# Four graph layers on eight cores: last pair's layer 3 graph by graph, mask spread ahead of the first product, new order on every engine

## The edit

Layer 3 of the last pair is done one graph at a time: `THIRD` replaces `BACK` for layers 2 and 3's norms, layer 3's products and the stores, and graph 15 has banks of its own. For the last group ScalarE takes the relu, and VectorE's residual multiplies by the degree factor and adds in one instruction. GpSimd's norm function is split into the power (`root`) and the shift (`shift_mean`), and the shift is left out where VectorE applies the norm. `w0` leads the SyncE queue, the mask row leads the ScalarE queue, and `matrices` goes ahead of the last part of group 0. The lists of calls of all four engines are new. Cut to its core:

```diff
+RELU_LAST = [12, 14, 15]
+THIRD = [(0, 4), (4, 8), (8, 12), (12, 14), (14, 15), (15, 16)]
         def turn_bank(a):
-            return ps_1 if a == LAST[0] else ps_3
+            return {14: ps_1, 15: ps_r}.get(a, ps_3)
         def bank3(a):
-            return ps_0 if a == LAST[0] else ps_n if a >= GRAPHS - Q else ps_3
+            return {12: ps_n, 14: ps_0, 15: ps_z}.get(a, ps_3)
+        def by_vector(i, a):
+            return a < Q if i < 2 else i == 3 and a == GRAPHS - 1
         # SyncE
+            sp.dma_start(w0[:, :], w0_d).then_inc(s_w0, 16)
             load_part(0, XT, ADJ)
             load_part(0, X, X)
+            sp.dma_start(matrices[:, 0:4 * P], matrices_d[:, 0:4 * P]).then_inc(s_matrices, 16)
             load_part(0, ADJT, ADJT)
-            sp.dma_start(matrices[:, 0:4 * P], matrices_d[:, 0:4 * P]).then_inc(s_matrices, 16)
...
-            for a, b in BACK:
+            for a, b in THIRD:
                 g = a // Q
-                sp.wait_ge(*((s_x4_last, b - a) if (a, b) == LAST else (s_x4, b)))
+                sp.wait_ge(*((s_x4_last, 1) if by_vector(3, a) else (s_x4, b)))
         # TensorE, first and last calls of the list
-            interp(0, 2); interp(2, 4); scores(0, 2); spread_mask(0); scores(2, 4); spread_mask(1); turn_prob(0, 2)
-            spread_mask(2); attend(0, 2); turn_prob(2, 4); spread_rows(); attend(2, 4); spread_mask(3); aggregate(0, 2)
-            aggregate(2, 4); weigh1(0, 2); weigh1(2, 4); interp(4, 8); scores(4, 8); centred_weights(); turn_x2(0)
+            spread_mask(0); spread_mask(1); interp(0, 2); interp(2, 4); scores(0, 2); scores(2, 4); turn_prob(0, 2)
+            attend(0, 2); turn_prob(2, 4); attend(2, 4); centred_weights(); spread_rows(); spread_mask(2)
+            spread_mask(3); aggregate(0, 2); aggregate(2, 4); weigh1(0, 2); weigh1(2, 4); interp(4, 8); scores(4, 8)
...
-            pass_messages(3); weigh3(8, 12); gates_x(12, 14); gates_nmp(12, 14); aggregate3(8, 12); gates_conv(12, 14)
-            gates_x(14, 16); gates_nmp(14, 16); gates_conv(14, 16); turn_y(12, 14); weigh3(12, 14); turn_y(14, 16)
-            weigh3(14, 16); aggregate3(12, 14); aggregate3(14, 16)
+            taps(3, 20, 26); weigh3(8, 12); pass_messages(3); gates_x(12, 14); aggregate3(8, 12); gates_x(14, 16)
+            gates_nmp(12, 14); gates_conv(12, 14); gates_nmp(14, 16); gates_conv(14, 16); weigh3(12, 14); turn_y(12, 14)
+            turn_y(14, 15); turn_y(15, 16); weigh3(14, 15); weigh3(15, 16); aggregate3(12, 14); aggregate3(14, 15)
+            aggregate3(15, 16)
         # ScalarE
-                act.dma_start(w0[:, :], w0_d).then_inc(s_w0, 16)
                 act.dma_start(mask_row, mask_d).then_inc(s_mask_in, 16)
+            def relu_last(a, b):
+                act.wait_ge(s_out3ps, third(b))
+                free(act, s_x4, b - Q)
+                act.activation(res3[:, cols(a, b)], bank3(a)[:, cols(a, b)], ACT.Relu).then_inc(s_relu_last, 1)
...
-            fetch(); take_inter(0, 2); take_mask(0); take_inter(2, 4); exps(0, 2); take_probT(0, 2); exps(2, 4)
-            take_probT(2, 4); take_mask(1); take_mask(2); take_rows(); high_parts(CONV1); high_parts(EVEN_A)
-            take_mask(3); high_parts(EVEN_B); take_agg(0, 2); take_agg(2, 4); take_inter(4, 8); high_parts(ODD_A)
+            fetch(); take_mask(0); take_mask(1); take_inter(0, 2); take_inter(2, 4); exps(0, 2); take_probT(0, 2)
+            exps(2, 4); take_probT(2, 4); take_mask(2); take_mask(3); high_parts(CONV1); high_parts(EVEN_A); take_rows()
+            take_agg(0, 2); take_agg(2, 4); high_parts(EVEN_B); high_parts(ODD_A); high_parts(ODD_B); take_inter(4, 8)
...
-            norm3(4, 8); gate_r(12, 14); gate_z(12, 14); take_gh(14, 16); gate_n(12, 14); gate_r(14, 16); gate_z(14, 16)
-            gate_n(14, 16); norm3(8, 12); norm2(12, 14); norm2(14, 16); norm3(12, 14)
+            take_gh(14, 16); gate_z(12, 14); gate_r(12, 14); gate_r(14, 16); gate_n(12, 14); gate_z(14, 16)
+            gate_n(14, 16); norm3(8, 12); norm2(12, 14); relu_last(12, 14); norm2(14, 15); relu_last(14, 15)
+            norm2(15, 16); relu_last(15, 16); norm3(12, 14); norm3(14, 15)
         # VectorE
             def residual3(a, b):
-                dve.wait_ge(s_relu3, back(b))
                 dve.wait_ge(s_x3, b)
+                if a in RELU_LAST:
+                    dve.wait_ge(s_relu_last, RELU_LAST.index(a) + 1)
+                    for q in range(a, b):
+                        ins = dve.scalar_tensor_tensor(out=col(res3, q), in0=col(res3, q), scalar=dm[:, q:q + 1], in1=col(x3, q),
+                                                       op0=ALU.mult, op1=ALU.add)
+                    ins.then_inc(s_res3, 1)
+                    return
...
-            conv_low(3); relu3(8, 12); reset_gate(12, 14); keep(12, 14); moments3(8, 12); update(12, 14)
-            reset_gate(14, 16); keep(14, 16); update(14, 16); moments(3, 8, 12); moments2(12, 14); moments2(14, 16)
-            moments(2, 12, 14); moments(2, 14, 16); scale_lin3(12, 14); scale_lin3(14, 16); relu3(12, 14)
-            residual3(12, 14); relu3(14, 16); moments3(12, 14); residual3(14, 16); moments3(14, 16); moments(3, 12, 14)
-            moments(3, 14, 16); norm3(14, 16)
+            conv_even(3); low_nmp(3); conv_low(3); relu3(8, 12); moments3(8, 12); moments(3, 8, 12); keep(12, 14)
+            reset_gate(12, 14); reset_gate(14, 16); update(12, 14); keep(14, 16); update(14, 16); moments2(12, 14)
+            moments2(14, 15); moments2(15, 16); moments(2, 12, 14); moments(2, 14, 15); moments(2, 15, 16)
+            scale_lin3(12, 14); scale_lin3(14, 15); scale_lin3(15, 16); residual3(12, 14); moments3(12, 14)
+            residual3(14, 15); residual3(15, 16); moments3(14, 15); moments3(15, 16); moments(3, 12, 14)
+            moments(3, 14, 15); moments(3, 15, 16); norm3(15, 16)
         # GpSimd
-            def root_norm(i, a, b):
+            def root(i, a, b):
                 ...
                 pool.tensor_tensor(rstd[i][:, c], var[i][:, c], half[:, 0:b - a], ALU.pow).then_inc(s_rstd[i], 1)
+            def shift_mean(i, a, b):
                 ...
                 pool.tensor_scalar(minus_mean[i][:, c], mv[i][:, c, 0], -1.0, 0.0, ALU.mult, ALU.add).then_inc(s_mean[i], 1)
                 pool.wait_ge(s_rstd[i], n)
                 pool.tensor_tensor(shift[i][:, c], minus_mean[i][:, c], rstd[i][:, c], ALU.mult).then_inc(s_shift[i], 1)
...
-            root_norm(3, 4, 8); bias3(12, 14); residual3(8, 12); bias3(14, 16); root_norm(3, 8, 12)
-            root_norm(2, 12, 14); scale_bias3(12, 14); root_norm(2, 14, 16); scale_bias3(14, 16); root_norm(3, 12, 14)
-            root_norm(3, 14, 16)
+            bias3(12, 14); bias3(14, 16); root(3, 8, 12); shift_mean(3, 8, 12); root(2, 12, 14); scale_bias3(12, 14)
+            shift_mean(2, 12, 14); root(2, 14, 15); root(2, 15, 16); scale_bias3(14, 15); scale_bias3(15, 16)
+            shift_mean(2, 14, 15); shift_mean(2, 15, 16); root(3, 12, 14); shift_mean(3, 12, 14); root(3, 14, 15)
+            shift_mean(3, 14, 15); root(3, 15, 16)
```

More of the change, by code:

```diff
@@ L68, in mid, with third @@
     return max(0, -(-q // Q))
+def third(q):
+    return sum(a < q for a, _ in THIRD)
 def back(q):
@@ L277, in pieces_to, with shifts_to @@
         def pieces_to(i, q):
-            return front(q) if i < 2 else back(q)
+            return front(q) if i < 2 else third(q)
+        def by_vector(i, a):
+            return a < Q if i < 2 else i == 3 and a == GRAPHS - 1
+        def shifts_to(i, q):
+            pieces = FRONT if i < 2 else THIRD
+            return sum(a < q and not by_vector(i, a) for a, _ in pieces)
         def slot(i, q):
@@ L597, in turn_y @@
                 pe.wait_ge(s_y, back(b))
-                if a == LAST[0]:
-                    pe.wait_ge(s_gr, back(b))
+                if a >= LAST[0]:
+                    pe.wait_ge(s_gr, back(b) if a == LAST[0] else back(LAST[0]))
                 else:
-                    free(pe, s_relu3, back(earlier(turn_bank, BACK, a)))
+                    free(pe, s_relu3, third(earlier(turn_bank, THIRD, a)))
                 for q in range(a, b):
@@ L608, in weigh3 @@
                 pe.wait_ge(s_y, back(b))
-                if a == LAST[0]:
-                    pe.wait_ge(s_gz, back(b))
+                if a >= LAST[0]:
+                    pe.wait_ge(s_gz, back(b) if a == LAST[0] else back(LAST[0]))
                 elif a >= GRAPHS - Q:
@@ L619, in aggregate3 @@
             def aggregate3(a, b):
-                pe.wait_ge(s_lin3d, back(b))
+                pe.wait_ge(s_lin3d, third(b))
                 for q in range(a, b):
@@ new lines, in _ @@
+            spread_mask(3); aggregate(0, 2); aggregate(2, 4); weigh1(0, 2); weigh1(2, 4); interp(4, 8); scores(4, 8)
+            turn_x2(0); interp(8, 12); conv1(0); scores(8, 12); message(0); taps(0, 0, 4); turn_prob(4, 8)
```

(93 more changed lines are left out.)

44 lines of the change are left out of this document (11 added, 33 removed).

## The computation

```python
# per graph: x 128x128, adj 128x128; nodemask all ones here
def L0(x, mask, adj, W):
    sim = (x @ W) @ x.T * adj
    return softmax(where(mask, sim, -1e30)) @ x
def L1(x, adj, weight, bias):
    return adj @ (x @ weight) + bias
def L2(x, ...):                       # gated layer
    h = relu(bn(conv1(x.T)));  h = bn(conv1d(h, 17 taps)); x_conv = relu(h + x.T).T
    s = x @ w_se.T + b_se;     A = exp(-dist(s, s)) * adj
    x_nmp = A @ relu(x @ w_msg.T + b_msg)
    gi, gh = [x_conv, x_nmp] @ w_ih.T + b_ih, x @ w_hh.T + b_hh
    r, z = sigmoid(gi_r + gh_r), sigmoid(gi_z + gh_z)
    return (1 - z) * tanh(gi_n + r * gh_n) + z * x
def L3(x, adj, W, b):
    d = rowsum(adj) ** -0.5
    return relu((adj * d[:, None] * d[None, :]) @ (x @ W.T + b))
x = layernorm(x + L0(x)); x = layernorm(x + L1(x))
x = layernorm(x + L2(x)); x = layernorm(x + L3(x))
```

## Baseline

| | before |
|---|---|
| time, median of 3 | 152.25 us (152.19 to 152.33) |
| profiled execution: time / span of the slowest core | 152.34 / 150.5 us |
| spans of the eight cores | 147.8 to 150.5 us |
| TensorE busy | 124.6 us (83%) |
| VectorE busy | 90.8 us (60%) |
| ScalarE busy | 81.4 us (54%) |
| GpSimd busy | 79.2 us (53%) |
| chain that ended last | TensorE 69%, issue 10%, GpSimd 7%, DMA 5%, VectorE 4% |

### Its profile

How to read it: one execution, slowest core, us unless ns; L and a number is a source line. 1 busy time by engine, 2 the same in 40 slices (tenths; PEclk the granted TensorE clock), 3 DMA queues, 4 the chain that set the end, 5 groups by cost and what they waited for, 6 DMA issues and landing times.

```text
span 150.5 us, 2704 instructions; the slowest of 8 cores (147.8 to 150.5 us)
## 1 busy us (share of the span) xinstructions
PE 124.6 (83%) x805; PEld 108.4 (72%) x805; DVE 90.8 (60%) x330; ACT 81.4 (54%) x189; POOL 79.2 (53%) x161
## 2 busy tenths in 40 slices
PE   0097949779999999999999999999999999982510
PEld 0064528436998998899997889998889999971400
DVE  0124353898798934578787059737449686597561
ACT  3015661249795498854367980633968075851702
POOL 7005029712899870695067648266082876235422
PEclk9999999999999999999999999999999999999555
DMA  2999993000000000000000000000000100100102
GB/s 55 197 302 307 326 360 131 2 0 0 7 2 0 4 0 0 0 0 7 0 0 0 0 0 4 0 2 0 0 7 8 64 0 4 68 2 0 72 0 70
DMA packets 2466, 7.52 MB, mean 50 GB/s; under 512 B 530, under 2 KB 915, under 8 KB 1939
## 3 DMA queue, kind: packets, MB, share of 16 engines
q1 hardware_dynamic: 2160, 7.28, 15.3%
q10 hardware_dynamic: 292, 0.08, 0.3%
HBM read 6.31 MB, written 1.05 MB: 49 GB/s over the span
## 4 chain that ended last, share of the span: by engine, by line
PE 69%; issue 10%; POOL 7%; DMA 5%; DVE 4%; ACT 2%; DVEq 0%; POOLq 0%; ACTq 0%
PE ps_n L385 6%; PE ps_n L387 6%; PE ps_n L386 6%; DMA w<-in_w 5%; PE ps_r L385 4%; PE ps_r L386 4%; PE ps_r L387 4%; POOL rstd L1171 4%; PE ps L445 3%; PE ps L452 2%; PE ps L513 2%; PE ps L434 2%; PE ps L616 2%; PE ps_h L385 1%; PE ps_z L387 1%
## 5 line engine op out<-in xcount | busy, mean ns | idle before, releaser
L1171 POOL TENSOR_TENSOR rstd<-var,half 128x4 f32<-128x4 f32 (+1 forms) x20 | 17.9, 895 | 23.7 <-DVE var L867 15.7
L792 ACT ACTIVATE x<-res,shift,rstd 128x128 f32<-128x128 f32 x38 | 15.8, 491 | 10.3 <-POOL shift L1177 10.3
L385 PE MATMUL ps_n<-h_hi,w_hi 128*128 128x256 f32 x72 | 21.1, 293 | 0.3 <-issue 0.3
L387 PE MATMUL ps_n<-h_hi,w_lo 128*128 128x256 f32 x72 | 20.5, 285 | 0.0
L386 PE MATMUL ps_n<-h_lo,w_hi 128*128 128x256 f32 x72 | 20.5, 285 | 0.0
L385 PEld LDWEIGHTS ps_n<-h_hi,w_hi 128*128 128x128 f32 x72 | 13.6, 189 | 1.0 <-issue 1.0
L386 PEld LDWEIGHTS ps_n<-h_lo,w_hi 128*128 128x128 f32 x72 | 13.6, 189 | 0.1
L387 PEld LDWEIGHTS ps_n<-h_hi,w_lo 128*128 128x128 f32 x72 | 13.6, 189 | 0.0
L852 DVE BATCH_NORM_STATS2 stats<-res 128x6 f32<-128x128 f32 x48 | 10.7, 281 | 0.4
L1199 POOL TENSOR_TENSOR h_lo<-h,h_hi 128x512 fp32r<-128x512 f32 x3 | 4.2, 1397 | 11.9 <-ACT h_hi L726 11.9
L385 PE MATMUL ps_r<-h_hi,w_hi 128*128 128x264 f32 x32 | 9.7, 302 | 0.0
(11 more groups left out here) (267 smaller groups left out, 400.4 us busy)
## 6 DMA issues: line engine op xcount, KB each, us to landing
inputs<-in_inputs SPq DMA_DIRECT2D x3, 1024.0 KB, 17.4
staging<-in_conv SPq DMA_DIRECT2D x1, 1152.0 KB, 12.5
out<-x SPq DMA_DIRECT2D x3, 256.0 KB, 2.0
staging<-in_gates SPq DMA_DIRECT2D x1, 576.0 KB, 14.9
inputs<-in_inputs SPq DMA_DIRECT2D x1, 512.0 KB, 6.7
inputs<-in_inputs SPq DMA_DIRECT2D x2, 256.0 KB, 8.6
matrices<-in_matrices SPq DMA_DIRECT2D x1, 256.0 KB, 8.9
out<-x SPq DMA_DIRECT2D x2, 128.0 KB, 1.8
```

What stands on the lines that cost most here:

```text
L385: pe.matmul(ps, wh, hi, start=start, stop=False)
L387: return pe.matmul(ps, wl, hi, start=False, stop=stop)
L792: act.activation((col2 if i == 0 else col)(out, q), (col2 if i < 2 else col)(src, q), ACT.Identity, bias=shift[i][:, j:j + 1], scale=rstd[ ...
L1171: pool.tensor_tensor(rstd[i][:, c], var[i][:, c], half[:, 0:b - a], ALU.pow).then_inc(s_rstd[i], 1)
```

## Forecast, written ahead of the run

The prediction took TensorE as the bound in the nearly always busy middle. From 152.25 us it took 2.8 (head), added 0.3 (middle) and took 0.4 (tail), giving 149.35 us; it predicted 149.4 us, range 147.9 to 151.2.

## On the chip

Faster: a run takes 4.5% less time than it did.

| | before | after |
|---|---|---|
| time, median | 152.23 us (152.19 to 152.33) | 145.40 us (145.28 to 145.63) |
| ratio | | 0.9552 (0.9536 to 0.9569) |
| span of the slowest core | 150.5 us | 143.5 us |
| spans of the eight cores | 147.8 to 150.5 us | 142.6 to 143.5 us |
| TensorE busy | 124.6 us | 122.4 us |

The kernel is 6.8 us faster, where 2.9 us were forecast, and the time lies under the range (147.9 to 151.2 us).

What follows compares the result with a forecast made beforehand.

Steps and rivals of the forecast that it cites:

- The head: TensorE's latency-bound chain for the first four graphs: 3.8 + 0.6 - 1.6, a net gain of about 2.8 us.
- the middle: From the head to the last gates: same TensorE work, which is the bound; earlier start kept, 0.3 us lost.
- 4.4 us off the chain: Head, before the second pair's attention: three mask spreads and the row spread, 3.8 us, and ScalarE's mask copy, 0.6 us.
- The price: Head: two mask spreads put first, estimated at 7.8 to 9.3 us, delay the first product by about 1.6 us.
- an earlier start would be kept: Middle: TensorE's work is the same and is the bound, so the head's net gain of about 2.8 us stays.
- new waits: Middle: waits brought by the change, for which the prediction took off 0.3 us.
- The tail: Small dependent operations behind the last gates, up to the last store: net gain of about 0.4 us.
- The earlier power for graphs 8 to 12: Tail: their layer 3 norm no longer sits ahead of GpSimd's last layer 2 powers, freeing about 0.8 us.
- the work by single graphs: Tail: a single graph's aggregation, together with ScalarE's relu, saves some 0.8 us more.
- The price of a third power in the last norm: Tail: one more piece adds a power with mean and shift, 1.16 us between two powers, partly hidden.

## Looking back

### Why the prediction had the right direction and less than half of the size

**What made the kernel 6.8 us faster.** By stretches of the slowest core, whose span fell by 7.0 us: 3.9 us to the first layer 2 product, 2.6 us between it and the last gate product, 0.5 us behind that. The head is the largest part: the spreads of mask and bias rows left the chain, and GpSimd's shift with them. The new queues and the new head alone brought the kernel from 152.3 to 149.6 us. The rest is the order of calls in the middle together with a tail that fits it. With the old order in the middle of the new kernel it took 149.7 us instead of 145.4, though 1.4 us of that loss belong to the place where the two orders meet; with the new order and the old tail it took 148.1 us. A part of the 7.0 us is the cores' lying closer together: the first product came at 6.3 to 7.6 us on the eight cores before and at 6.7 to 7.3 us after, and the mean span of the cores fell by 6.2 us.

**The head was forecast at 2.8 us. Alone it gave 2.7 us, and that is luck, for both terms of its sum were off; in the full kernel it gave 3.9.** The prediction took 4.4 us off the chain (three mask spreads, the row spread, one copy on ScalarE) and charged 1.6 us for two spreads ahead of the first product, on the estimate that the mask row would lead by a little and its spreads end at 9.3 us. The price was one of the steps that failed. The row landed at 2.29 us instead of 7.01, the spreads ran from 4.45 to 5.63 us, and TensorE then still waited 1.36 us for the group's load. With the old queues in the new kernel the row landed at 5.0 to 6.9 us, the first product came at 7.4 to 9.4 us, and the kernel took 147.2 us: the price exists, but only with the old queues. On the slowest core before, the row was issued 0.4 us behind the 64 KB of w0 on its queue, with a load of 512 KB started on the other queue meanwhile; it was usable at 7.0 us and w0 at 7.6 us. At the front of SyncE's queue w0 itself landed in 1.9 us instead of 6.9. The Trainium skill, "DMA: Bandwidth & Descriptors", section "Queues, rings and completion order", says that the semaphore write of a DMA engine lands only behind all the earlier writes of that DMA engine, across its queues; the 7.0 us of the row and the 7.6 us of w0 in the kernel before agree with that, and no run here tells it from plain queueing.

**The other term, 4.4 us off the chain, was too large.** With the new head alone the stretch from the first product to the first layer 2 product fell by 2.8 us, from 25.1 to 22.3. TensorE now waits 0.8, 0.6 and 0.6 us for ScalarE's probabilities and their copies, where before a spread stood in that time, and one old wait of 1.0 us is gone. A piece taken off a chain uncovers the wait that it covered. In the full kernel the stretch is 21.8 us, since GpSimd no longer computes a shift between two powers of layer 1's norm (all three kernels that keep this shift take 22.3 us at the same clock, all three that leave it out 21.8 us); the prediction had no term for that in the head. The remaining 0.6 us are the earlier first product on the slowest core (7.0 against 7.6 us); over the eight cores its mean is 7.0 us after and 6.9 us before.

**The middle was forecast at 0.3 us slower and gave 2.6 us. This is the step that failed most: 2.9 of the 4 us that were missed.** The prediction argued that TensorE's work there is the same and TensorE is the bound, so that an earlier start would be kept and new waits would cost 0.3 us; it put the waits that the old order already had at nothing. TensorE is the bound in the middle, but a full row of nines is not proof that it has no waits. The same four turns of probabilities of graphs 4 to 8 in the timeline of TensorE, before and after:

```profile
35.87 1.49 PE L426 MATMUL ps_z<-matrices,prob 128*128 128x128 f32 x4
```

```profile
33.91 0.60 PE L444 MATMUL ps_z<-matrices,prob 128*128 128x128 f32 x4
```

And the messages of group 3, each with the instruction that follows them, which is another one in the new order:

```profile
124.08 1.06 PE L513 MATMUL ps<-near_adjT,msg 128*128 128x128 f32 x8
125.26 0.46 PE L616 MATMUL ps<-w3c,y 128*128 128x128 f32 x2
```

```profile
119.24 1.06 PE L531 MATMUL ps<-near_adjT,msg 128*128 128x128 f32 x8
120.05 0.36 PE L403 MATMUL ps_r<-x2T_hi,w_hi 128*128 128x256 f32 x1
```

Both are shown as busy for 1.06 us, but the next instruction starts 1.18 us after their start before, and 0.81 us after. Over the whole middle the sum is 101.3 against 98.8 us for the same 721 matmuls, all at full clock. Of this difference, 0.3 us were shown as idle time of TensorE (0.77 against 0.45 us), and 2.2 us were counted as busy. The Trainium skill, "Perfetto Trace Analysis", section "Tensor Engine Instruction (MATMUL, LD_WEIGHTS)", says that the end of a TensorE instruction is an estimate by the profiler. The last two rows agree: the second starts at 120.05 us, ahead of the shown end of the first, 120.30 us. Starting the middle 3 us earlier did not shorten it (101.3 us with the new head alone), and neither did GpSimd's split of power and shift (102.7 us with the old order in the new kernel). It is the order, together with the tail that follows it: with the old tail and the old joint power and shift behind the new order it is 99.8 us. It is not one call of it: moving the turns behind the first taps on TensorE alone left the middle at 101.6 us, since the wait came back one group later.

**The tail was forecast at 0.4 us and gave 0.5.** The earlier power for graphs 8 to 12 and the work by single graphs gave 0.7 us together behind the last `y`; no kernel separates them. Ahead of it 0.2 us were lost, with the old tail as well, so the cause of these stays open. The price of a third power in the last norm was as forecast: 1.17 us from the first to the second. With the old tail the stretch behind the last `y` was 11.68 us again. The size of 0.4 us is right for these stretches only: put on top of the new head and middle, the new tail and the split of power and shift brought the kernel from 148.1 to 145.4 us.

**The parts do not add up one by one.** On top of the new head, the new tail with the old middle changed nothing (149.6 and 149.7 us), the new middle with the old tail gave 1.5 us, and both gave 4.2 us. The new tail and the split bring 2.7 us with the new middle (3.1 us of span): 0.7 us stand behind the last `y`, 0.7 us behind the messages of group 3, where the new order of the last gates fills a wait of 0.5 us, 0.5 us in the head, where the shift is gone, and 0.3 us early in the middle, whose cause stays open; the first product also came 0.7 us earlier on the slowest core. With the old middle the same tail loses 1.4 us where the two orders meet, and that eats what it gains elsewhere.

### What to carry to other kernels

Before taking a saturated engine as incompressible, measure its dense stretch from start to start and compare each kind of instruction with its fastest occurrence: short waits hide inside "busy", and here 2.2 of the 2.6 us that the new order won in 101 had been counted so. Small rows that an early step depends on belong at the very front of a queue, ahead of the bulk; this pays only if the calls that use them are moved as well, and the calls pay only if the row is early (0.3 us for the queues alone, 1.8 us with the calls). A list of calls should be judged as a whole over all engines, since the one call that was moved by itself here only moved its wait. And a stretch may be compared between two kernels only on cores of the same clock: the head before took 25.1 us on most cores, and 23.7 us on the two that had 2.4 GHz for 3.4 us early in it.

### What the runs showed of the hardware that was not expected

- An 8 KB row issued first on its queue was usable at 2.3 to 2.8 us; issued second, 0.4 us later, at 5.0 to 7.0 us, on all eight cores of every kernel here. The 64 KB of w0 landed 1.9 us after their issue at the front of SyncE's queue, and 6.9 us after it at the front of ScalarE's, beside the 512 KB on SyncE's.
- The comparison of that row on VectorE took 2.02 us at 2.29 us, and 1.22 us at 6.93 us, for the same instruction. It is not slower work: wherever it started between 2.29 and 2.80 us, it ended at 4.31 us, on every core. GpSimd fills large tiles until 3.2 us, and its next two fills, of 4 and 16 columns, take 0.10 us each in the kernel before and 1.2 us beside this comparison. So the two engines seem to have held each other up; this is read from the times, no run separates it. It also holds the early spreads back to 4.45 us.
- GpSimd's power of -0.5 on 128 partitions took 0.54 us for one column, 0.70 us for two and 1.02 to 1.16 us for four: a piece costs mostly by being there, which is why three powers in the last norm cost a whole microsecond more than two.
- From the first layer 2 product to the last gate product the eight cores of one kernel agree within 0.1 us, while the start of the first product differs by up to 1.4 us between them (6.25 to 7.63 us before), and the stretch behind it by as much again (23.65 to 25.09 us), by whether the clock was full for 3.4 us of it. In the kernel before the slowest core is the one whose first product starts last.
